# Gated linear attention, then a channel-mix FFN: order of the loads at the seam of the two stages, and of one V copy in the scan

### What is the reference?

```python
# x: (8, 4096, 1024); 4 heads, key width 256, value width 512
q, k, v = x @ Wq * 256**-0.5, x @ Wk, x @ Wv              # 1024, 1024, 2048 wide
gk = log_sigmoid(x @ gk_w1 @ gk_w2 + gk_b2) / 16
S = S * exp(gk_t)[..., None] + k_t[..., None] * v_t       # per head, step by step
o_t = q_t @ S
o = o * rsqrt(mean(o*o) + 1e-5) * g_norm_w * silu(x @ Wg)
x = layernorm(x + o @ Wo)
# channel mix
x_prev = x shifted by one token
xr, xk = mu_r*x + (1-mu_r)*x_prev, mu_k*x + (1-mu_k)*x_prev
x = layernorm(x + sigmoid(xr @ W_r.T) * (relu(xk @ W_k.T)**2 @ W_v.T))
```

### What does the change do?

Three orders are changed, and no arithmetic. On SyncE the last two of the four stores of tile 14 are taken out of the loop and put behind the load of the first o tile, so the last piece of Wo goes to its scratch, and the whole of Wo comes back, without waiting for the gating of these two pieces. On GpSimd the load of WK2 waits for the first o tile, that of WV2 for the second. In every scan step VectorE copies the third quarter of V out of PSUM before it gates the second piece of o, where it was the other way round.

```diff
@@ vector_program, loop over j
                 half_gated(j, s, 0)
                 sums(j)
+                v_copy(j, 2, 4 * j + 3)
                 half_gated(j, s, 1)
-                v_copy(j, 2, 4 * j + 3)
                 mid_state(j, s, 0)
@@ gpsimd_program
             E.wait_ge(s_kp, 2 * NT)
             E.wait_ge(s_wcv, 48)
+            E.wait_ge(s_ot[0], 16)
             E.dma_start(out=WK2[:, :], in_=wkb_d[:, :]).then_inc(s_w2[2], 16)
+            E.wait_ge(s_ot[1], 16)
             E.dma_start(out=WV2[:, :], in_=wvb_d[:, :]).then_inc(s_w2[3], 16)
@@ sync_program, loop over j
                 if j > 1:
-                    for u in range(4):
+                    for u in range(4 if j < NT - 1 else 2):
                         store_half(j - 1, u)
                 E.wait_ge(s_wsm, j + 1)
                 E.dma_start(out=wob_d[j, :, :], in_=WSB[:, :]).then_inc(s_wss, 16)
@@ sync_program, seam
             E.wait_ge(s_gp, 4 * NT)
             load_o(0)
+            store_half(NT - 2, 2)
+            store_half(NT - 2, 3)
             E.wait_ge(s_kp, 2 * NT)
             load_x(0)
             load_o(1)
```

### Where does the old version spend its time?

One profiled execution on the slowest core, in us unless ns is written; L12 is line 12 of the kernel. 1 busy time (PEld: TensorE's weight loads), 2 busy tenths in 40 slices (PEclk: granted clock), 3 DMA queues, 4 the chain that ended last, 5 costly groups with the idle time before them and its releaser, 6 DMA issues.

```text
span 1476.1 us, 22711 instructions; the slowest of 8 cores (1469.1 to 1476.1 us)
## 1 busy us (share of the span) xinstructions
PE 1398.1 (95%) x8312; PEld 791.2 (54%) x8312; DVE 814.0 (55%) x1369; ACT 623.7 (42%) x922; POOL 100.6 (7%) x105
## 2 busy tenths in 40 slices
PE   4999999999999999999999937999999999999995
PEld 2465655654664665565466533555555555555553
DVE  1136665576666666657666622555555555555553
ACT  1455364455446436444534602333333333333332
POOL 2001000001000100000000000000000000000000
PEclk9999999999999999999999978999999999999998
DMA  9964153306212541230231178643445555444111
GB/s 137 167 125 98 45 100 72 72 30 111 75 37 58 93 85 38 72 73 29 59 74 37 39 208 233 144 101 100 101 106 109 105 123 104 127 126 104 44 43 58
DMA packets 160863, 135.11 MB, mean 92 GB/s; under 512 B 132657, under 2 KB 134961, under 8 KB 158642
## 3 DMA queue, kind: packets, MB, share of 16 engines
q1 hardware_dynamic: 151538, 86.01, 24.0%
q0 software_dynamic: 9216, 47.65, 16.4%
HBM read 91.11 MB, written 44.04 MB: 92 GB/s over the span
## 4 chain that ended last, share of the span: by engine, by line
PE 90%; DMA 4%; DVE 2%; ACT 1%; issue 1%; POOL 0%; SPq 0%; DVEq 0%; ACTq 0%; POOLq 0%
PE PX L183 24%; PE PX L205 15%; PE PY L490 13%; PE PY L532 8%; PE PX L557 7%; PE PX L549 7%; PE PX L193 3%; PE PY L301 3%; PE PY L264 3%; DMA OT<-o_scr 2%; DMA WV<-wv 2%; PE PY L266 2%; PE PX L490 2%; DVE F L818 1%; PE PX L320 1%
## 5 line engine op out<-in xcount | busy, mean ns | idle before, releaser
L183 PE MATMUL PX<-WG,XT 128*128 128x512 bf16 x896 | 202.5, 379 | 2.3 <-DVE V L782 2.2
L183 PE MATMUL PX<-WV,XT 128*128 128x512 bf16 x896 | 200.2, 379 | 0.0
L490 PE MATMUL PY<-WO,OT 128*128 128x512 bf16 x896 | 195.7, 379 | 0.0
L183 PEld LDWEIGHTS PX<-WG,XT 128*128 128x128 bf16 x896 | 86.7, 98 | 110.2 <-issue 7.8
L490 PEld LDWEIGHTS PY<-WO,OT 128*128 128x128 bf16 x896 | 87.7, 98 | 102.7
L183 PEld LDWEIGHTS PX<-WV,XT 128*128 128x128 bf16 x896 | 87.1, 98 | 99.4
L723 ACT ACTIVATE SJ<-U 128x1024 bf16<-128x1024 f32 x32 | 33.8, 1057 | 235.7 <-DVE U L939 235.7
L812 DVE SCALAR_TENSOR_TENSOR SG<-PY,rms,SG 128x512 bf16<-128x512 f32 x112 | 78.5, 743 | 81.3 <-ACT rms L616 81.3
L205 PE MATMUL PX<-XT,WQ 128*128 128x256 bf16 x1024 | 118.6, 275 | 0.0
L837 DVE SCALAR_TENSOR_TENSOR S<-S,EAC,PY 128x512 f32<-128x512 f32 x112 | 78.6, 744 | 72.3 <-PE PY L301 72.3
L610 ACT ACTIVATE SQJ<-PY 128x512 bf16<-128x512 f32 x128 | 75.2, 594 | 96.2 <-PE PY L266 93.3
(11 more groups left out here) (113 smaller groups left out, 1696.6 us busy)
## 6 DMA issues: line engine op xcount, KB each, us to landing
o_scr<-SG SPq DMA_DIRECT2D x64, 256.0 KB, 2.0
XB<-x SPq DMA_DIRECT2D x16, 1024.0 KB, 6.6
out<-W POOLq DMA_DIRECT2D x15, 1024.0 KB, 8.3
XT<-xt POOLq DMA_DIRECT2D x16, 512.0 KB, 7.0
WS<-wo SPq DMA_DIRECT2D x16, 512.0 KB, 6.4
WV<-wv POOLq DMA_DIRECT2D x4, 1024.0 KB, 28.0
WG<-wg POOLq DMA_DIRECT2D x4, 1024.0 KB, 51.4
wo_scr<-WSB SPq DMA_DIRECT2D x16, 256.0 KB, 2.2
```

Of the source, the lines that this page charges most:

```text
L183: mm = E.matmul(ps[:, ng * 512:(ng + 1) * 512], xt[:, kc * 256 + tb * 128:kc * 256 + tb * 128 + 128], w[:, blk * 4096 + kc * 512:blk * 409 ...
L490: mm = E.matmul(ps[:, ng * 512:(ng + 1) * 512], OT[i % 2][:, kc * 256 + tb * 128:kc * 256 + tb * 128 + 128], WO[:, kc * 1024 + ng * 512:kc ...
```

### What were the times without the change?

| what | value |
|---|---|
| median of three runs | 1477.42 us |
| time of the profiled execution | 1477.66 us |
| span of its slowest core (core 3) | 1476.1 us |
| spans of the eight cores | 1469.1 to 1476.1 us |
| TensorE busy | 1398.1 us (95%) |
| VectorE / ScalarE / GpSimd busy | 814.0 / 623.7 / 100.6 us |
| chain that ended last | TensorE 90%, DMA 4%, VectorE 2% |
| issue to landing, 4 MB of WO | 31.6 us |
| issue to landing, 2 MB each of WK2, WV2, WR2 | 15.4, 22.4, 10.7 us |
| DMA rate in 860 to 870, 870 to 880, 880 to 890, 890 to 900 us | 219, 340, 291, 252 GB/s |
| granted TensorE clock in the same four stretches | 0.83, 0.50, 0.50, 0.64 |
| DMA rate in 830 to 845 us | 19 GB/s |

### What was predicted before the run?

TensorE was taken to bound the kernel. The terms 30.9 + 1.4 + 1.5 - 2.5 = 31.3 us came off 1477.4 us, giving 1446.1 us, with a range of 1442.5 to 1453.5 us.

### Did it help?

Run time went down by 1.7%.

The kernel after takes 1452.99 us (median of four runs, 1451.87 us at best) against 1477.55 us before (a median of four too, as an execution of 1502.84 us joins the three): a ratio of 0.9832, with a 95% interval of 0.9810 to 0.9854, which is 24.8 us less (28 to 22 us). The longest execution of each kernel, 1502.84 us before and 1716.97 us after, was in a slow state of the chip and is left out of the ratio, as such executions are in the experiments too. The profiled execution took 1451.87 us; its slowest core is core 2 with a span of 1450.3 us, where core 3 had 1476.1 us before.

What follows compares the result with a forecast made beforehand.

Steps and rivals of the forecast that it cites:

- The 30.9 us wait for the first o tile: At the seam, TensorE's wait until the first o tile is in OT; earlier Wo was to remove all 30.9 us.
- The first product at the full clock, 1.4 us: First Wo product after the seam's wait: 7.1 us instead of 8.5 us, a gain of 1.4 us.
- The V copy, 1.5 us: Scan steps: the earlier V copy could give up to 2.2 us; 1.5 us were counted.
- The new waits, 2.5 us: Behind 861 us, x, second o tile, WK2, WR2 and WV2 share the DMA engines: a loss of 2.5 us.
- The way to no gain that was named: At the seam the wait only moves to second o tile, WR2, x and YT: 1476 us; same 0.02, slower 0.01.

### Why the sum was right in its large terms and too small in the new waits

The forecast was 1446.1 us, and 1453.0 us were measured: 24.8 us of gain instead of 31.3 us. The main cause of the gain is the earlier load of Wo. With the two last stores of tile 14 put behind the load of the first o tile and nothing else changed, the kernel took 0.9841 of its time before (23.5 us of 1478 us).

**The 30.9 us wait for the first o tile: right.** The reason given was that WO, the o tile, WK2 and WV2 came all at once, and that Wo asked for at 830 us would need 12 to 17 us. It was asked for at 825.4 us and landed 18.5 us later, a little slower than that, but 14 us before TensorE's first product with it at 858.0 us; the o tile, with only the last of Wo beside it, took 6.7 us and not 32.5 us.

**The first product at the full clock, 1.4 us: right.** It took 7.07 us and not 8.51 us. The granted clock had been 0.50 in the idle stretches of before and was 1.00 here.

**The V copy, 1.5 us: right in kind, half its size.** The scan became 3.1 us shorter in the mean of the cores (3.5 us from slowest core to slowest core), by the copy alone, and 734.5 us long on every core where it had differed by 2 us from core to core. The listed waits were 2.2 us, of which only a part had been counted, and they do not cover the 3.1 us. With the copy alone the whole kernel became 2.5 us faster (0.9983, interval 0.9974 to 0.9993).

**The new waits, 2.5 us: the step that failed.** The forecast said that some 9 MB would end near 893 us and set four times by which the second o tile, x of tile 1, YT and WR2 are wanted. The price was far too low. The wait for XR, the input of the first WR2 product, grew from 2.6 to 11.8 us on the slowest core, and the granted clock behind it was 0.53, so that the first WR2 products took 9.9 us instead of 7.1 us: 9.2 + 2.8 = 12.0 us against 2.5 us. In the mean of the cores the wait grew by 7.8 us and these products by 1.4 us, 9.2 us in all. Three things were wrong in that step:

- The window was left where it stood on the old clock. The forecast let the transfers begin at 861 us, end at 893 us, and be wanted at 883 us (second o tile), 890 us (x of tile 1), 896 us (YT) and 901 us (WR2), which are the old times less the 30.9 us. But the scan ended 5.3 us earlier (3.5 us of the V copy, 1.8 us of a shorter start), so the transfers began at 856 us, and with the faster first product all four were wanted nearly 7 us earlier: at 876.4, 883.4, 889.3 and 894.5 us. That x landed at 892.7 us, close to the 893 us of the forecast, is luck: it is 36 us behind the start of the window and not 32 us, as 9.9 MB moved at 268 GB/s by then and not 9 MB at 290 GB/s.
- The last of the 9 MB was taken for any transfer. SyncE issues in order: the second o tile held it for 16.2 us beside WK2, then came WR2, then x, then YT. The second o tile (875.6 us) and WR2 (887.3 us) landed in time. x landed 9.2 us late, with a serial chain of 11 us behind it (residual, norm, gating, shift, XR), so its delay reached TensorE in full; YT landed at 896.6 us, 7.3 us late, and would have held the shift nearly as long without x.
- No price was set for the clock behind a new idle stretch, though the old one had shown it.

**What made most of the new wait: the 2 MB of WV2 in a window that was full.** The DMA engines were busy at a share of 0.95 to 1.01 from 860 to 890 us. When WV2, issued at 876 us and wanted only by the first product with it at 934 us, was held until YT of tile 0 was there, the wait for XR fell from 8.4 to 11.8 us to 3.1 to 6.9 us, the seam (from the scores of tile 15 to the first product with WK2) from 55.5 to 50.1 us in the mean of the cores, and the ratio to before from 0.9832 to 0.9778. When instead x was issued ahead of WR2 and WV2 left where it was, x was in time, but the transposes of YT took 14.3 us and came late in its place, and the seam stayed at 55.3 us (ratio 0.9813, interval 0.9799 to 0.9828). With both edits the seam was 47.4 us. When WK2 was moved as well as WV2, but inside the window, the time gained nothing over WV2 alone (0.9779). So the amount of data in the window sets most of the wait, and while the window was full the order in the queue only chose which transfer was late. The Trainium skill, "DMA: Bandwidth & Descriptors", section "Issuing engines are not separate DMA queues", says that DMAs started from different engines run on the same 16 DMA engines and interleave. The traces agree: WV2 comes from GpSimd's queue and x from SyncE's, and without WV2 the load of x took 13.1 us instead of 19.2 us.

**The holds of WK2 and WV2: neutral.** Without them and without the V copy the second o tile took 22.3 us beside both weights, TensorE waited 3.8 to 5.5 us for it, and then only 2.5 to 4.6 us for XR; the seam was 54.8 us in the mean of the cores, and 55.5 us with them. They keep the second o tile in time and put the same bytes in the way of x and YT.

**The way to no gain that was named** (the second o tile at 32.5 us beside WK2, with WR2 and x behind it) did begin: the tile took 16.2 us, and x behind it came late. It came to 12 us and not to 30. Its 1476 us was not added up: the two prices given for it, 11 and 14 us, make 1471 us at most, and x and YT had none.

**Where the time fell in the range was in part luck.** Between the slowest cores the terms add up to 30.9 + 1.4 + 3.5 - 12.0 = 23.8 us, and the shorter start, which no edit touches, gives another 1.8 us. The upper end of the range was 1453.5 us. Without the 2 us that the V copy gave beyond its 1.5 us, and without that start, even the profiled execution of 1451.9 us would have come to some 1455.7 us, above it. The chance of 0.97 for faster holds for the direction, as the whole interval lies below 1. If faster is to mean 2% or more, 1.7% counts as no change, which had been given 0.02, though the range itself reached up to a gain of only 1.6%.

**Not tried: the order in the programs of VectorE and ScalarE.** XR of tile 0 waits for x of tile 1 only because the residual of tile 1 and its squares stand ahead of the last gating and the shift of tile 0 there. On the slowest core YT landed at 896.6 us and the shift began at 898.8 us, so with the gating and the shift first some 2 us are to be had, an estimate from these two times; with WV2 held it is as much, 892.3 against 894.4 us.

### What carries over to other kernels?

When a wait of 30 us is removed at a seam, move the start of the window and every later deadline by all the gains of the sum, and list the transfers of the new window in the order in which they can be issued, with the serial chain that hangs on each; each that lands late is priced with its chain and with the clock that an idle TensorE loses. Ask also of each link of such a chain whether it needs the data or only stands behind in a program. A load that is wanted nearly 60 us later does not belong in a window that is already full, whichever engine issues it: moving it out made the seam 5.4 us shorter here, while changing the order within the window made it 0.2 us shorter before and 2.7 us after that, the last in one profiled execution of a kernel whose times were otherwise uneven.

### What did the runs show of the hardware?

- A transposing load keeps SyncE from issuing anything else while it is under way, and for longer the fuller the DMA engines are: the same 1 MB took 4.4 to 4.8 us on the cores where Wo had landed within 1.6 us of its start, 6.7 us where Wo was landing for 4.4 us more, 10.1 us beside 1 MB of x, 16.2 us beside x and WK2, 22.3 us beside x, WK2 and WV2, and 32.5 us beside Wo, WK2 and WV2. The plain loads of 1 to 4 MB in the same queue held it 0.4 to 0.5 us each. The two transposes of YT of tile 0 took 2.7 us before the change, and 12.2 and 14.3 us in the full window.
- Behind an idle stretch of 12 us the granted clock was 0.53 over the 10 us in which the products began again, and 7.1 us of products took 9.9 us. A short idle stretch did it too, but not every time: before the change TensorE waited 2.5 to 2.6 us at this place on all eight cores, and the same 32 products took 8.7 us on three of them and 7.1 us on the other five.
- With WV2 held and x ahead of WR2, four of six executions had one to three cores some 10 to 20 us longer than the others; the profiled execution was of the other kind, and the cause is open.
